# Taking the last chunk's second router exponential on GpSimd instead of ScalarE, with its weights made at a later tile

## The diff under test

The second exponential of the last chunk leaves ScalarE's loop (tile 16) and becomes one GpSimd instruction, e to the power of the difference, 128x4, between the gathers of part 0 and the sends of part 2. The VectorE step that makes weights of it (part 5 of `route`) moves from tile 21 to tile 34. A 128x4 constant is filled at the start.

```diff
 LATE_PROJECT, LATE_RESIDUAL, LATE_TOKENS, LATE_TURN, LATE_LOGITS, LATE_KEEP = 3, 4, 6, 7, 9, 10
-LATE_ROUTE = {10: 0, 12: 1, 13: 2, 14: 3, 15: 4, 21: 5}
-LATE_EXP = {11: 0, 16: 1}
+LATE_ROUTE = {10: 0, 12: 1, 13: 2, 14: 3, 15: 4, 34: 5}
+LATE_EXP = {11: 0}
 LATE_COUNT, LATE_PLACE = 16, {17: 0, 18: 1, 19: 2}
...
+        euler = sb("euler", [P, TPC])
...
             own.inc(nc.gpsimd.memset(neg_half[:, :], -0.5))
+            own.inc(nc.gpsimd.memset(euler[:, :], float(np.e)))
...
+            def last_weights():
+
+                pool.wait_ge(d_s, NC_)
+                n = slice(NT - TPC, NT)
+                nc.gpsimd.tensor_tensor(wtop[:, 1, n], euler[:, :], wtop[:, 0, n], ALU.pow).then_inc(ed_s, 1)
...
             gather_part(0)
+            last_weights()
             send_part(2)
             gather_part(1)
             gather_part(2)
```

## The computation

```python
mod = (silu(c) @ wmod).reshape(1, 6, 1, -1)
sa, ca, ga, sb, cb, gb = (mod[:, i] for i in range(6))
ga, gb = (2 * (g >= 0) - 1) * maximum(abs(g), 0.25) for g in (ga, gb)
h = layernorm(x) * (1 + ca) + sa
x = x + ga * attention(h)                  # causal, with ALiBi slopes
h = layernorm(x) * (1 + cb) + sb
probs = softmax(h @ router_w.T)            # first exponential
top_w, top_idx = top_k(probs, 2)
top_w = softmax(top_w)                     # second exponential
combine = sum(one_hot(top_idx, 8) * top_w[..., None], axis=1)
y = einsum('tef,edf->ted', silu(einsum('td,efd->tef', h, w1)), w2) * expert_scale
x = x + gb * einsum('te,ted->td', combine, y)
```

## Where the time went without the edit

| what | value |
|---|---|
| time, median of 3 runs | 585.2 us (584.65 to 585.96) |
| the profiled execution | 584.42 us, span 582.6 us |
| TensorE matmul busy | 495.7 us (85%) |
| VectorE busy | 456.4 us (78%) |
| ScalarE busy | 403.3 us (69%) |
| GpSimd busy | 176.2 us (30%) |
| granted TensorE clock, mean | 0.955 |
| TensorE busy in 504 to 510 us, of 6 us | 6.00 |
| GpSimd busy in 528 to 534 us, of 6 us | 0.00 |
| GpSimd busy in 546 to 552 us, of 6 us | 5.18 |
| last matmuls of the expert loop | about 563 us |

### One profiled run, no edit

One profiled execution on the slowest core, in us unless ns is written; L12 is line 12 of the kernel. 1 busy time (PEld: TensorE's weight loads), 2 busy tenths in 40 slices (PEclk: granted clock), 3 DMA queues, 4 the chain that ended last, 5 costly groups with the idle time before them and its releaser, 6 DMA issues.

```text
span 582.6 us, 15494 instructions
## 1 busy us (share of the span) xinstructions
PE 495.7 (85%) x5876; PEld 266.1 (46%) x5876; DVE 456.4 (78%) x775; ACT 403.3 (69%) x778; POOL 176.2 (30%) x291
## 2 busy tenths in 40 slices
PE   4756777889999999999999998998988997999960
PEld 2422233343243343243343333334434987999960
DVE  3689999989989998988998998986688744653442
ACT  4922456669878888888888888787788464555520
POOL 3410000010022120410214001057075681870884
PEclk9975899999999999999999999999899997999995
DMA  6593121000012530222300000100221212333332
GB/s 156 198 292 74 30 56 29 1 3 4 11 29 60 169 131 2 92 74 44 78 10 4 2 2 4 30 9 6 88 78 57 78 60 75 104 102 92 106 87 72
DMA packets 38263, 37.86 MB, mean 65 GB/s; under 512 B 7088, under 2 KB 33904, under 8 KB 37560
## 3 DMA queue, kind: packets, MB, share of 16 engines
q1 hardware_dynamic: 35808, 32.26, 20.0%
q0 software_dynamic: 2048, 4.20, 2.4%
q10 hardware_dynamic: 336, 0.42, 0.2%
HBM read 20.05 MB, written 16.61 MB: 63 GB/s over the span
## 4 chain that ended last, share of the span: by engine, by line
PE 51%; ACT 8%; POOL 8%; DVE 6%; issue 4%; DMA 1%; ACTq 0%; POOLq 0%; DVEq 0%
PE pv L744 18%; PE b L777 13%; ACT probs L1295 6%; PE b L716 6%; PE b L851 4%; PE b L868 4%; POOL raw L1470 4%; DVE part L1012 3%; PE b L691 3%; POOL pause L1442 2%; POOL slot_scratch L1449 1%; ACT raw L1265 1%; PE b L646 1%; PE b L842 1%; PE b L663 1%
## 5 line engine op out<-in xcount | busy, mean ns | idle before, releaser
L1295 ACT ACTIVATE probs<-b 128x512 f32<-128x512 f32 (+1 forms) x576 | 298.6, 571 | 77.2 <-PE b L691 34.3
L1012 DVE TENSOR_REDUCE part<-b 128x2 f32<-128x1024 f32 (+2 forms) x320 | 327.4, 1060 | 25.2 <-PE b L691 11.7
L744 PE MATMUL pv<-probs,v_cur 128*32 128x256 f32 (+1 forms) x2432 | 175.3, 370 | 0.3 <-ACT probs L1295 0.2
L777 PE MATMUL b<-aug 55*128 55x512 bf16 (+3 forms) x640 | 113.2, 352 | 24.8 <-ACT probs L1295 20.6
L716 PE MATMUL b<-aug 52*128 52x512 bf16 (+3 forms) x640 | 115.8, 361 | 20.1 <-DVE part L1012 17.2
L777 PEld LDWEIGHTS b<-aug 55*128 55x128 bf16 x640 | 36.9, 93 | 135.7 <-ACT probs L1295 129.8
L744 PEld LDWEIGHTS pv<-probs,v_cur 128*32 128x32 f32 x2432 | 49.9, 108 | 66.5 <-issue 38.9
L851 PE MATMUL b<-hTt,inverse 128*128 128x128 f32 x424 | 58.1, 281 | 1.3 <-ACT hTt L1316 1.1
L868 PE MATMUL b<-w2T_sb,hst 128*128 x424 | 57.1, 279 | 1.2 <-ACT hst L1322 0.8
L851 PEld LDWEIGHTS b<-hTt,inverse 128*128 128x128 f32 x424 | 53.2, 197 | 1.9 <-issue 1.3
L868 PEld LDWEIGHTS b<-w2T_sb,hst 128*128 128x128 f32 x424 | 52.5, 195 | 1.8 <-issue 1.6
(11 more groups left out here) (150 smaller groups left out, 379.0 us busy)
## 6 DMA issues: line engine op xcount, KB each, us to landing
xt<-slot_scratch SPq DMA_DIRECT2D x53, 64.0 KB, 1.9
y_scratch<-aug SPq DMA_DIRECT2D x53, 64.0 KB
slot_scratch<-slots SPq DMA_DIRECT2D x3, 1024.0 KB, 8.6
aug<-q_scratch SPq DMA_DIRECT2D x6, 384.0 KB
aug<-k_scratch SPq DMA_DIRECT2D x6, 384.0 KB
w2T_sb<-in_w2T SPq DMA_DIRECT2D x1, 2048.0 KB, 7.6
aug<-in_w1T SPq DMA_DIRECT2D x8, 256.0 KB
q_scratch<-pieces SPq DMA_DIRECT2D x4, 384.0 KB, 2.8
```

The costliest lines, as they stand in the source:

```text
L744: return mm(pv[32 * hh:32 * hh + 32, c0:c1], v_cur[:, kb, hh, :], probs[:, step_ % 2, hh, at_:at_ + c1 - c0], start=(kb == 0 and c0 == 0), ...
L777: done.append(mm(pair[half][:, at_:at_ + w], k_aug[g % 2][n, b, kb * P:kb * P + P], q_aug[g % 2][n, b, (j + 1) * CW - w:(j + 1) * CW], sta ...
L1012: ins = nc.vector.tensor_reduce(dst, b1[:, slot:slot + 2, at_:at_ + w], AX.X, ALU.max)
L1295: nc.scalar.activation(probs[:, p % 2, hh, 0:w], b2[:, (n2 - 1) % RING2, 0:w], ACT.Exp).then_inc(exp_done, 1)
```

## Measured

New time over old: 0.9975, so close to no change.

The changed kernel took 583.82 us (median of 17 runs, 582.77 to 585.55) against 585.42 us for the kernel before in the same comparison (17 runs, 584.27 to 586.69): a ratio of 0.9975, with a 95% interval of 0.9964 to 0.9986. The forecast was 584.3 us, a ratio of 0.9985: the range held the time, but the likeliest class, within 0.2%, was missed. The profiled execution took 582.85 us, its span is 581.0 us.

A forecast was written before the change was run, and what follows sets the result against it. TensorE's matmuls were taken to set the pace up to tile 37, then GpSimd's 24 gathers carry the chain to the end. The sum was 585.2 - 0.87 = 584.3 us, with a range of 583.4 to 585.2 us.

The forecast's parts named there:

- What goes away: ScalarE's Exp at tile 16 with two 1.28 us table loads; the second makes a Silu late, TensorE waits, 0.87 us saved.
- Whole 0.87 us to the end: Expert loop: whatever brings tile 37 forward brings the end forward, so the 0.87 us is on the path and saved.
- What is added lies off the path: GpSimd's power, 1.04 to 1.50 us, fits its 15.39 us idle; VectorE's 1.7 us step delays two `keep`s, gone by tile 37.
- 585.2 - 0.87: Whole kernel: the time before less the saving at tile 16, giving 584.3 us.
- The way in which the time might have come out slower: VectorE's delay grows and still holds at tile 37; gathers start about 1.5 us later, 585.8 us; slower by over 0.2%: 0.06.

## Review

### Why the prediction was half right

**The main cause of the gain is twofold, about half each.** The changed kernel gained 1.46 us (ratio 0.9975, interval 0.9964 to 0.9986). About 0.7 us is TensorE's wait at tile 16, the part that was predicted: from the turn ahead of that step to the end the kernel takes 87.50 us instead of 88.24 us, and 88.21 us when an Exp with its two table loads is put back into the changed kernel. The other 0.7 us is at the start and was not predicted: the new 128x4 constant moves the tiles declared behind it by 32 bytes, and the first stretch, from the first store of the query and key pieces to the second maximum, takes 38.19 us instead of 38.90 us. With a never-written tile at the constant's place and nothing else, the kernel before takes 38.18 us there, at a ratio of 0.9987 (0.9972 to 1.0002); with the constant filled but placed behind all tiles it takes 38.89 us, at 1.0001. The two sum to 0.74 + 0.71 = 1.45 us; that this is so near to 1.46 us is partly chance, as over the profiles of all kernels the two stretches differ by 0.68 and 0.69 us.

**What goes away: right in kind, near in size.** The prediction said that the second table load makes a Silu late, that TensorE waits for it, and that 0.87 us is saved. The step behind tile 16, from one first product to the next, went from 2.83 to 1.89 us, 0.94 us. The 1.96 us of the next step, which the prediction took off, was itself 0.06 us above the regular 1.90 us. With an Exp put back at tile 16 of the changed kernel, a load of 1.28 us started at 493.08 us, its Exp at 494.38 us, 0.02 us behind the load's end, and the second load at 494.95 us, 0.02 us behind the Identity ahead of it (494.49 + 0.44). Of the Trainium skill, "ScalarE: Activation LUTs", section "What ACT_TABLE_LOAD costs", gives 1283 ns for a load and about 1380 ns of drain with every switch. The load agrees with the trace; no drain of that size is seen on either side of it, and the measurement decides.

**Whole 0.87 us to the end: not quite.** The prediction carried the whole saving at tile 16 through to tile 37. Without the wait at tile 16 VectorE, which places part 2 at tiles 17 to 19, becomes the later engine: one step takes 2.07 us where 1.90 is regular, the next 1.96 us, and the stretch to the end gains 0.74 us, not 0.94. With the Exp left out of the kernel before and the weights still made at tile 21 more is given back: then the stretch is 87.93 us, against 87.54 us with the weights at tile 34. So the later tile, which the prediction took as a cost to be hidden, keeps 0.4 us of the gain.

**What is added lies off the path: right for the instructions.** GpSimd's power took 1.12 us (1.04 to 1.50 forecast), and GpSimd still idled for 13.43 us before the gathers. Making the weights at tile 34 made one `keep` of VectorE 0.85 us and the next 0.18 us late (1 and 0.3 forecast), and nothing by tile 37.

**The step that failed is the sum, "585.2 - 0.87".** It had a term for every instruction that was moved and none for the new constant. The constant, declared in the middle of the list, changes the addresses of the tiles behind it, and here the start-up, where ScalarE waited for the stores of one of these tiles (`pieces`) to land, became 0.7 us shorter: that wait ends 11.2 us behind the first store instead of 11.9 us. Which of the moved tiles makes it was not separated. That put the gain at 0.25%, past the bound of 0.2% beneath which 0.62 of the chance had been laid. That the range held the time all the same is luck in part: its 0.9 us to either side had room for a term that the sum lacked. The way in which the time might have come out slower, a delay of VectorE that still holds at tile 37, did not occur.

### What to carry to other kernels

A lone function with its two table loads on ScalarE, inside a loop that TensorE paces, cost TensorE 0.7 us net at one tile and 1.2 to 1.3 us at each of six others here, though ScalarE's two instructions take only 1.06 us of a tile's 1.90 us; the second load of 1.28 us stands right in front of a Silu. Move such a function to an engine that waits anyway, and then look for the engine that becomes the late one. When a change declares a tile, compare the stretches that it doesn't touch as well: here the new addresses were worth as much as the change. Split the two traces at fixed events and compare stretch by stretch; where runs spread by several us in between, two stretches that repeat to 0.2 us settle what the medians can't.

### What the runs showed of the hardware

- The place of tiles in their partitions changed the time of transfers from them. With `pieces` at 294 x 256 + 224 bytes the issue of one of its stores took 632 to 659 ns (medians of five profiles), with `pieces` at 295 x 256 bytes 504 to 518 ns (six profiles), for the same bytes; in the start-up the move was worth 0.7 us on the path. The Trainium skill, "DMA: Bandwidth & Descriptors", section "How a descriptor splits into AXI transactions", says that a descriptor that doesn't start at a multiple of 256 B costs extra beats, which agrees with the direction; which boundary it is, which of the moved tiles counts, and whether it acts where the tiles are read or written, was not separated.
- Where a second product may start only behind a late `keep`, the turn behind it comes late, though the product itself runs in its usual time. In the changed kernel such a `keep` ended at 501.54 us (501.25 + 0.29) and the turn behind the product that may not start without it began to load its weights at 503.10 us, 1.56 us later; with the Exp left out of the kernel before and the weights at tile 21 one ended at 506.47 us (506.18 + 0.29) and the turn began at 508.02 us, 1.55 us later. The rows to be turned had landed some 3 to 5 us before, so they are not the cause. TensorE seems to need that time to get past eight products and the load of the next expert's number; this reading was not tested.
